# Folding the first attention of a two-attention vision block to 14 channel rows, on row groups of the array

**Profiler page.** How to read it: one execution, slowest core, us unless ns; L and a number is a source line. 1 busy time by engine, 2 the same in 40 slices (tenths; PEclk the granted TensorE clock), 3 DMA queues, 4 the chain that set the end, 5 groups by cost and what they waited for, 6 DMA issues and landing times.

```text
span 379.2 us, 7451 instructions; the slowest of 8 cores (362.1 to 379.2 us)
## 1 busy us (share of the span) xinstructions
PE 303.9 (80%) x2734; PEld 239.6 (63%) x2734; DVE 227.0 (60%) x500; ACT 188.8 (50%) x299; POOL 87.8 (23%) x104
## 2 busy tenths in 40 slices
PE   0137726398679899999999999999998899797864
PEld 0002515255557767878887888879787788576643
DVE  3552421372286774386985987768686767656822
ACT  6401203615124334627578486595866564557650
POOL 5116752543576511013020211000100102010000
PEclk9999999999995855999999999999999999999996
DMA  7999979969999621665735891870621701716000
GB/s 186 242 225 235 232 93 218 209 136 178 210 226 210 159 43 38 81 113 97 97 78 87 162 158 37 138 105 0 119 28 38 118 25 48 116 51 110 3 16 16
DMA packets 35321, 44.37 MB, mean 117 GB/s; under 512 B 11456, under 2 KB 32406, under 8 KB 35286
## 3 DMA queue, kind: packets, MB, share of 16 engines
q1 hardware_dynamic: 35286, 43.91, 59.4%
HBM read 35.42 MB, written 8.47 MB: 116 GB/s over the span
## 4 chain that ended last, share of the span: by engine, by line
PE 46%; DMA 16%; ACT 12%; SPq 10%; DVE 6%; issue 5%; POOL 3%; DVEq 0%; POOLq 0%
DMA xs<-in_x_dram 11%; SPq L592 8%; PE banks L1076 6%; PE banks L851 6%; PE banks L1159 6%; DMA kept<-pieces 4%; ACT stack L1171 4%; PE banks L962 3%; PE banks L824 3%; PE banks L1036 3%; PE banks L871 3%; PE banks L1074 3%; PE banks L874 2%; PE banks L1089 2%; POOL xs L730 2%
## 5 line engine op out<-in xcount | busy, mean ns | idle before, releaser
L824 PE MATMUL banks<-stack 104*128 104x197 bf16 (+2 forms) x384 | 49.6, 249 | 8.2 <-ACT stack L1171 4.5
L851 PE MATMUL banks<-stack 96*69 96x197 bf16 (+2 forms) x384 | 50.2, 256 | 2.2 <-DMA stack<-kept 0.6
L1374 DVE TENSOR_REDUCE part<-xs 112x14 f32<-112x896 f32 (+1 forms) x24 | 31.4, 1315 | 32.7 <-POOL xs L730 10.9
L824 PEld LDWEIGHTS banks<-stack 104*128 104x128 bf16 (+1 forms) x384 | 35.3, 112 | 14.6 <-ACT stack L1171 7.0
L851 PEld LDWEIGHTS banks<-stack 96*69 96x69 bf16 (+1 forms) x384 | 36.9, 113 | 11.4 <-issue 3.5
L1171 ACT ACTIVATE stack<-banks 8x788 bf16<-8x788 f32 x48 | 39.4, 821 | 7.9 <-PE banks L862 6.9
L740 POOL TENSOR_TENSOR pieces<-rest,pieces 128x591 bf16<-128x591 f32 x8 | 10.5, 1317 | 89.7 <-ACT pieces L1171 89.7
L827 PE MATMUL banks<-causal_t,ident_b 128*128 128x128 bf16 (+1 forms) x192 | 26.8, 228 | 0.0
L1171 ACT ACTIVATE pieces<-banks 128x591 bf16<-128x591 f32 x16 | 10.7, 667 | 32.0 <-PE banks L1089 15.4
L871 PE MATMUL banks<-p,va 128*32 128x197 f32 x384 | 24.8, 340 | 0.4 <-ACT p L1321 0.2
L1076 PE MATMUL banks<-wp,o_t 128*128 128x192 f32 x96 | 24.1, 396 | 0.0
(11 more groups left out here) (199 smaller groups left out, 721.6 us busy)
## 6 DMA issues: line engine op xcount, KB each, us to landing
xs<-in_x_dram SPq DMA_DIRECT2D x24, 784.0 KB, 13.0
stack<-kept SPq DMA_DIRECT2D x128, 73.9 KB, 4.7
kept<-pieces SPq DMA_DIRECT2D x48, 147.8 KB, 2.8
stack<-kept SPq DMA_DIRECT2D x32, 147.8 KB, 4.6
out_dram<-y SPq DMA_DIRECT2D x8, 96.0 KB
p<-in_L_ffn_Wqkv_dram SPq DMA_DIRECT2D x1, 432.0 KB
out_dram<-y SPq DMA_DIRECT2D x8, 51.8 KB
p<-in_L_attn_w_attn_dram SPq DMA_DIRECT2D x1, 288.0 KB
```

Source lines behind the costliest of these rows:

```text
L824: ins = pe.matmul(dst, key(i, n, h, KR)[:, k0:k1], query(i, n, h, KR)[:, queries:T], start=True, stop=(n == 1))
L851: ins = pe.matmul(bank[:, k, 0:nk], query(i, n, h, GR)[:, q0:q1], key(i, n, h, GR)[:, 0:nk], start=not first, stop=(not masked or (first a ...
L1374: return dve.tensor_reduce(part[i % 2][:, t, :], x_buffer(i, t)[:, 0:rows * IMG].rearrange("p (r j w) -> p j r w", r=rows, w=P), AX.XY, AL ...
```

**Timings so far.**

| | before |
|---|---|
| time, median of three | 382.26 us |
| profiled execution, span of its slowest core | 379.2 us (cores 362.1 to 379.2) |
| TensorE busy | 303.9 us, 80% |
| VectorE / ScalarE / GpSimd busy | 227.0 / 188.8 / 87.8 us |
| DMA moved | 44.37 MB, 35321 packets, 11456 of them under 512 B |
| chain that ended last | TensorE 46%, DMA 16%, ScalarE 12%, DMA issue queue 10% |

**Reference program.**

```python
pooled = x.reshape(64, 12, 14, 16, 14, 16).sum(axis=(3, 5))        # x: (64, 12, 224, 224) fp32
h = einsum('bcij,ce->bije', pooled, channel_weights).reshape(64, 196, 192)
h = concatenate([cls_tok, h], axis=1)                              # 197 tokens, 12 heads of 16
h = h + attn(layernorm(h))     # attention 1: qkv with bias, CAUSAL, scale 192**-0.5, projection
h = h + ffn(layernorm(h))      # attention 2: qkv + top-2-of-8 low-rank experts (rank 16, x2),
                               # full softmax, scale 16**-0.5, projection
```

**Modification.**

- Attention 1's scores are not taken from projected queries and keys. The start of the program folds, for each head, the 14-row query and key weights into one 14 x 14 matrix (`w_scores`). For each image `kq1` makes `keys`, and a score matmul multiplies `ptn` by `keys` in fp32 over 32 rows; four heads lie on the four row groups of 32 and write to four PSUM banks. `ptn` is held four times, one copy for each row group.
- The row maxima are turned and subtracted from spare rows of `ptn` (`ptm`, step `shifted1`), in place of the split maxima and three broadcasts by ScalarE. One mask matmul covers up to three heads.
- The values are `ptn` turned; values and output projection are folded (`w_values`). The residual and bias come in as 14 more rows of `o_t`, put there by GpSimd (`low_rows`, `residual`), in place of two matmuls.
- All DMA of attention 1's pieces is gone (80 of 160 stack transfers, 24 of 48 keeps).
- Operands with 13 to 104 rows are widened to 128 rows filled with zeros.
- ScalarE copies three PSUM results (`taken1`, `taken2`, `routed`) to SBUF, from which VectorE reads them. The router's selection uses match_replace in place of max_index and compares.
- Weight loads have longer runs and are placed near the start; x loads no longer count as steps of the queue. PSUM is one tensor from which steps take 1 to 4 neighbouring banks. All start times of PLAN are new.

```diff
-    "load0": (60, 640, 1421, 2130, 3369, 4199, 5515, 6096),
...
+    "load0": (419, 462, 1617, 3672, 5946, 6256, 7128, 8041),
...
-        pairs = [ctx.enter_context(nc.psum_tensor(f"banks{2 * n}_{2 * n + 1}", [128, 4 * SL], F32)) for n in range(N_PAIRS)]
...
+        psum = ctx.enter_context(nc.psum_tensor("banks", [128, 16 * SL], F32))
...
-        pt = [sb(f"pt{n}", [NQ, TP]) for n in range(PT_DEPTH)]
...
+        pt = [sb(f"pt{n}", [128, TP]) for n in range(PT_DEPTH)]
...
+        k_side = sb("k_side", [128, HT, 2 * RG])
+        qv_side = sb("qv_side", [128, 2, HT, 128])
+        w_scores = sb("w_scores", [2 * RG, HT, 128])
+        w_values = sb("w_values", [128, HT, D])
...
+        ptm = [sb(f"ptm{k}", [128, T]) for k in range(2)]
+        keys = [sb(f"keys{k}", [128, HT, T]) for k in range(2)]
...
-            "weights_c": [(nat_b[:, m, :].rearrange("p (e r) -> p e r", e=E), bm_src[m]) for m in range(6)],
-
-            "weights_d": [(nat_p[:, m, t, :, 0:DH], pr_src[m, :, t]) for m in range(2) for t in range(3)]
+            "weights_c": [(nat_b.rearrange("p e k r -> p e (k r)"), Bm.rearrange("e (p k) r -> p e (k r)", k=BK))],
+
+            "weights_d": [(nat_w, Wproj.rearrange("(m p) d -> p m d", p=GR))]
             + [(nat_p[:, m, 0, 0, DH:DH + 1], bproj.rearrange("(m p a) -> m p a", p=GR, a=1)[m]) for m in range(2)],
...
-                elif step == "keep_high1":
-
-                    sp.wait_ge(act_done, at(i, "high1"))
-                    sp.wait_ge(landed["stack_high1"], landed_at(i, "stack_high1", age=1))
-                    sp.dma_start(kept[0][0],
-                                 pieces[0][:, 0].rearrange("p m t -> p (m t)")).then_inc(landed["keep_high1"], 16)
...
-                elif step == "low1":
-
-                    pool.wait_ge(act_done, at(i, "middle1"))
-                    pool.wait_ge(landed["keep_low1"], landed_at(i, "keep_low1", age=1))
-                    pool.tensor_tensor(pieces[0][:, 2], rest[0][:], pieces[0][:, 1], ALU.subtract).then_inc(pool_done, 1)
...
+                elif step == "low_rows":
+
+                    pool.wait_ge(act_done, at(i, "pooled_rows"))
+                    pool.wait_ge(pool_done, at(i, before=("residual",), depth=2))
+                    pool.tensor_scalar(low[i % 2][:], pt[i % PT_DEPTH][0:RG, 0:T], low_rows[:, 0:1], None, ALU.mult).then_inc(pool_done, 1)
+                elif step == "residual":
+
+                    pool.wait_ge(dve_done, at(i, "heads1"))
+                    pool.wait_ge(pool_done, at(i, "low_rows"))
+                    pool.tensor_tensor(o_t[0][i % 2][0:RG, 0, 0:T], o_t[0][i % 2][0:RG, 0, 0:T], low[i % 2][:], ALU.add).then_inc(pool_done, 1)
...
+            def raw_groups(i, step, tile, thirds):
+
+                (q0, q1), nk, pitch = ((0, T0), T0, T0) if tile == 0 else ((T0, T), T, SL)
+                rows, n = q1 - q0, len(thirds)
+                banks_of = by_group(step, i, rows)
+
+                for x, t in enumerate(thirds):
+                    for j in range(HG):
+                        pe.matmul(banks_of[:, j, pitch * x:pitch * x + nk], ptn[i % 2][RG * j:RG * j + RG, q0:q1],
+                                  keys[i % 2][RG * j:RG * j + RG, t, 0:nk], start=(x == 0), stop=False)
+                for j in range(HG):
+                    late = banks_of[:, j, 0:pitch * n].rearrange("p (t k) -> p t k", t=n)[:, :, q0:nk]
+                    ins = pe.matmul(late, ident_b[0:rows, 0:rows], causal[0:rows, 0:rows].unsqueeze(1).broadcast_to([rows, n, rows]),
+                                    start=False, stop=True)
+                ins.then_inc(pe_done, 1)
+
+            def shifted_groups(i, step, tile, thirds):
+
+                (k0, k1), pitch = ((0, T0), SL) if tile == 0 else ((T0, T), T1)
+                banks_of = by_group(step, i, k1 - k0)
+                for x, t in enumerate(thirds):
+                    for j in range(HG):
+                        rows = slice(RG * j, RG * j + RG)
+                        pe.matmul(banks_of[:, j, pitch * x:pitch * x + T - k0], keys[i % 2][rows, t, k0:k1], ptm[i % 2][rows, k0:T],
+                                  start=(x == 0), stop=False)
+                w, n = k1 - k0, len(thirds)
+                for j in range(HG):
+                    early = banks_of[:, j, 0:pitch * n].rearrange("p (t q) -> p t q", t=n)[:, :, 0:w]
+                    ins = pe.matmul(early, ident_b[0:w, 0:w], causal_t[0:w, 0:w].unsqueeze(1).broadcast_to([w, n, w]),
+                                    start=False, stop=True)
+                ins.then_inc(pe_done, 1)
+
...
+                elif step == "fold_scores":
+
+                    claim(i, step, after=("sides", "masks"))
+                    pe.matmul(place(step, i)[0:2 * RG, 0:HT * 128], row_sel[:, RG:3 * RG], key_ones[:], start=True, stop=False)
+                    for t in range(HT):
+                        ins = pe.matmul(place(step, i)[0:2 * RG, 128 * t:128 * t + 128], k_side[:, t, :], qv_side[:, 0, t, :],
+                                        start=False, stop=(t == HT - 1))
+                    ins.then_inc(pe_done, 1)
+                elif step == "fold_values":
+
+                    claim(i, step, after=("sides",))
+                    wait_weights(pe, "weights_a")
+                    pe.wait_ge(pool_done, at(0, "masks"))
+                    for t in range(HT):
+                        ins = pe.matmul(place(step, i)[:, SL * t:SL * t + D], qv_side[:, 1, t, :], wp1[:, t, :], start=True, stop=(t > 0))
+                        if t == 0:
+                            pe.matmul(place(step, i)[:, 0:D], low_sel[:], h0_w[0:NQ, :], start=False, stop=True)
+                    ins.then_inc(pe_done, 1)
+                elif step == "kq1":
+
+                    claim(i, "kq1", after=("scaled",))
+                    pe.wait_ge(act_done, at(0, "scores_fold"))
+                    for t, r in ((0, 0), (2, RG), (1, 0)):
+                        ins = pe.matmul(place("kq1", i)[:, SL * t:SL * t + T], w_scores[r:r + RG, t, :], ptn[i % 2][r:r + RG, 0:T],
+                                        start=True, stop=True)
+                    ins.then_inc(pe_done, 1)
+                elif step == "vt1":
+
+                    claim(i, "vt1", after=("scaled",))
+                    for t in range(2):
+                        ins = pe.transpose(place("vt1", i)[:, 16 * t:16 * t + NQ], ptn[i % 2][0:NQ, 128 * t:128 * t + 128], ident[0:NQ, 0:NQ])
+                    ins.then_inc(pe_done, 1)
+                elif step == "mx1_0":
+
+                    claim(i, "mx1_0", after=("keys1",))
+                    pe.wait_ge(pool_done, at(0, "masks"))
+                    raw_groups(i, "mx1_0", 0, (0, 1, 2))
...
+                elif step == "mt1":
+
+                    claim(i, "mt1", after=("max1_0", "max1_1", "max1_2"))
+                    pe.wait_ge(pool_done, at(0, "masks"))
+                    for t, (a, b) in enumerate(((0, T0), (T0, T))):
+                        ins = pe.transpose(place("mt1", i)[:, a:b], max_cols[0:b - a, t].rearrange("p j c -> p (j c)"), ident[0:b - a, 0:b - a])
+                    ins.then_inc(pe_done, 1)
+                elif step == "st1_0":
+
+                    claim(i, "st1_0", after=("shifted1",))
+                    shifted_groups(i, "st1_0", 0, (0, 1))
...
-                        pe.matmul(place("out1", i)[:, SL * tt:SL * tt + D], pt[i % PT_DEPTH][:, tok], h0_w[0:NQ, :], start=True, stop=False)
                         for t in range(3):
-                            ins = pe.matmul(place("out1", i)[:, SL * tt:SL * tt + D], o_t[0][i % 2][:, t, tok], wp1[:, t, :],
-                                            start=False, stop=(t == 2))
+                            ins = pe.matmul(place("out1", i)[:, SL * tt:SL * tt + D], o_t[0][i % 2][:, t, tok], w_values[:, t, :],
+                                            start=(t == 0), stop=(t == 2))
...
-                elif step == "v1":
-
-                    claim(i, "v1", after=("scaled",))
-                    pe.wait_ge(act_done, at(0, "folded"))
-                    for t in range(2):
-                        ins = pe.matmul(place("v1", i)[:, SL * t:SL * t + D], ptn[i % 2][:, 128 * t:128 * t + 128], w1[0:NQ, 2 * D:3 * D],
-                                        start=True, stop=True)
-                    ins.then_inc(pe_done, 1)
...
+                elif step == "keys1":
+
+                    act.wait_ge(pe_done, at(i, "kq1", before=SCORES[0], depth=2))
+                    copy(keys[i % 2][:], tiles("kq1", i)[:, 0:HT, 0:T])
+                elif step == "values1":
+
+                    act.wait_ge(pe_done, at(i, "vt1", before=("av1",)))
+                    act.wait_ge(dve_done, at(0, "clears"))
+                    copy(va[0][:, :, 0, 0:NQ], place("vt1", i)[:, 0:32].rearrange("p (t c) -> p t c", c=16)[:, :, 0:NQ])
...
+                elif step == "taken1":
+
+                    act.wait_ge(pe_done, at(i, "av1"))
```

(219 more changed lines are left out.)

677 lines of the change are left out of this document (312 added, 365 removed), and 266 rows, old and new, of tables (PLAN, SLOTS, STEPS).

**After the run.** The edit saved 8.8% of the run time.

The kernel after takes 347.42 us against 383.12 us of the kernel before beside it: 35.7 us less, a ratio of 0.9125 (95% interval 0.8997 to 0.9252). One of the four executions of the kernel after took 371.3 us, with the four cores of one die at a granted clock of 0.83 to 0.87, the other three 347.2 to 347.5 us; the ratios here leave such disturbed executions out.

The account below looks back on a forecast made before the run. The prediction took TensorE to set the pace once work flows, with idle time at the start; 382 - 10 (TensorE work) - 14 (start) = 358 us, 8 times in 10 between 340 and 380 us.

Parts of the forecast that it names:

- TensorE sets the pace once the work flows: Middle of the kernel: TensorE bounds the time, busy 39.71 of 40 us between 160 and 200 us.
- The start: First 80 us, with 44 us of idle TensorE time: less DMA traffic and longer, earlier weight loads take 14 us back.
- the 12.3 us wait for the stacks: Start of the kernel: TensorE waits 12.3 us for the attention stacks; attention 1 no longer goes through DRAM.
- The score matmuls: Attention 1, per image: 48 fp32 matmuls about 3 us, masks 2, weight loads perhaps 1, against 5.4 before; no gain or loss.
- the forecast's other side: Attention 1's scores: row groups do not overlap, 9 us more per image, near 420 us; half overlap 385; slower: 0.13.
- The folded projection: Projection, residual and values: two fp32 matmuls dropped, values projection shrunk; about 1.2 us less per image, 10 us over eight.
- The ScalarE copies: Added copies on ScalarE, against three broadcasts and two copies removed: they cost nothing on the path.

**Why the prediction was right, and where its sizes were off.**

The forecast was 358 us, between 340 and 380, faster with a chance of 0.82; it took 347.4 us. The way and the range were right; the gain was 35.7 us where 24 were forecast.

**The main cause, with its number.** On the slowest core 18.4 us of the gain are TensorE's idle time, most of it at the start. Weight loads in 64-byte runs held the one DMA issue queue for 27 us, and attention 1's first pieces went through DRAM behind the first of them. The kernel before with only these two taken away (loads in long runs, attention 1's transfers left out) took 362.5 us, 18.6 us less than the 381.1 us beside it. Its TensorE was idle for 56.2 us, as in the kernel after (56.9) and not as before (75.3); the means over the eight cores say the same, 56.6, 58.9 and 70.0 us. The other 15.0 us are TensorE's busy time: about 8 us less work at full clock, and about 7 us less lost to the lower clock (an estimate, below). The kernel after with the four small fp32 matmuls of the residual and values put back took 367.6 us, 20.2 us more; the change pays 8 us of that saving for its score matmuls.

**The step "TensorE sets the pace once the work flows": right.** 2.0 us of added matmuls per image (16 us) cost 20.2 us, and running the score matmuls one after another cost 134.7 us.

**The start, forecast at 14 us: right in kind, too small.** The idle time fell by 18.4 us. The step that was mis-sized took 14 us, near the 12.3 us wait for the stacks, as what the queue cost. That wait was only the last of a chain: long runs alone gave 7.8 us (373.3 us), leaving out attention 1's transfers alone 12.2 us (368.8 us), both 18.6 us. The short-run loads stood in the list of issues (6 of 48 KB and 6 of 24 KB), with no sum of the time for which they held the queue; the timeline of the queue has it, 14.65 and 12.41 us. The Trainium skill, page "DMA: Bandwidth & Descriptors", section "Specifications", asks for at least 512 bytes in a transfer for line rate; here the same bytes took 14.65 us to issue in 64-byte runs and 0.43 us in 3072-byte runs, so the trace agrees that short runs are dear, though what it shows is time at the issue queue and not the rate of the transfer.

**The start did not help as far as it moved.** The first scores came 31.7 us earlier (40.9 for 72.6 us), and the idle time of the first 80 us fell by 20.7 us. From 160 to 320 us TensorE idles 6.8 us more than before, in gaps that mostly ScalarE ends; in the stretches left (80 to 160 us, and after 320 us) it idles 4.5 us less, so the net is 18.4. With its new order the kernel after idles no less than with the two edits on the queue alone. The order was not tried by itself, so what it gives or costs stays open.

**The score matmuls, forecast at neither gain nor loss: nearly right.** Row groups overlap: 12 fp32 matmuls of 128 columns pass in 0.91 us on four row groups and in 2.87 us on one. All 48 cost 4.2 us against 13.2, a factor of 3.1. The Trainium skill, page "TensorEngine Tiling (Array Packing)", section "Theoretical Speedup", gives up to 4 times for a dimension of at most 32; the trace stays below that. With the masks, 6.4 us stand against 5.4 us before: 1.0 us more per image, 8 us in all, which the forecast left out as equal. The fear behind the forecast's other side was that the groups would not overlap. Its price of 9 us per image is what the kernel with all heads on one row group shows (13.2 less 4.2 us), but its sum was wrong: eight times 9 us on top of 358 are 430 us and not 420, and half of that gives 394 and not 385. That kernel took 482.1 us, since it was also granted less clock (0.837 on average in place of 0.922).

**The folded projection, forecast at 1.2 us per image: mis-sized.** It is 2.0 us: 1.3 us in the output projection (3.26 to 1.98 us) and 0.7 us in the values. So 16 us are saved and 8 us paid, a net of 8 us where the forecast had 10.

**The clock, which the forecast left out.** That leaves 7 of the 15 us of busy time. They go with the lower of TensorE's two levels (1.2 and 2.4 GHz). This is worked out from the traces; no run isolates it. Before, matmuls still passed at half speed at 104 us: four values matmuls took 0.66 us (104.33 to 104.99), against 0.33 us at 244 us.

```profile
104.33 0.88 PE L871 MATMUL banks<-p,va 128*32 128x197 f32 x8
104.99 0.46 PE L874 MATMUL banks<-p,va 69*32 69x69 f32 x8
```

After, the first twelve score matmuls of 128 columns took 1.60 us at 43 us (43.06 to 44.66) against 0.91 at full clock, but from 46.05 us four of 197 columns took 0.55 us, near the 0.50 of full clock.

```profile
43.06 1.67 PE L858 MATMUL banks<-keys,ptn 32*128 32x128 f32 x24
44.66 1.46 PE L862 MATMUL banks<-causal,ident_b 128*128 128x384 bf16 x4
```

So TensorE reached the upper level some 60 us earlier: after 28.9 us of busy time where it had been 56.7, busy for 16.8 of the last 20 us where it had been 14.8. Both kernels then had stretches at a granted clock of 0.50: before, 0.50 to 0.83 in the windows from 110 to 160 us; after, 0.50 from 50 to 70 us, and from 90 us on mostly 0.83 to 1.00. As an estimate, I price each kind of TensorE instruction at what it costs at full clock later than 170 us in the same run. The busy time of the slowest core is then 273 us of work and 31 us lost to the lower level before, 267 and 22 us after; the means over the eight cores are 275 and 24 before, 266 and 18 after. In the kernel with the four small matmuls put back it is 281 and 30 us, so the 20 us are 14 us more work and 8 us more lost to the lower level, with 2.7 us less idle time. Why the kernel after loses less to the lower level stays open. The earlier rise alone does not bring it: the kernel with only the two edits on the queue reached the upper level at 62 us and still lost 28 us on its slowest core (22 on average), in later stretches at a granted clock of 0.50.

**The ScalarE copies, forecast as free.** TensorE waits 0.6 us for the copies of the values' results in all. The copies were not taken away alone, nor was the router's new selection, so their own worth is not shown.

**What to carry to other kernels.**

Sum the time for which each kind of load holds its issue queue, not only the last wait that it causes: twelve short-run weight loads held it for 27 us, and one transfer in long runs for each of the two arrays was worth about 8 us. Where one engine is busy 39 of 40 us, price every small instruction by the distance of two starts; four fp32 matmuls of 14 rows per image were worth 20 us of 367. Where a contraction has 32 rows or less, try four row groups with four banks: the 48 score matmuls passed 3.1 times faster here than on one.

**What the runs showed that was not expected.**

- More work cost clock as well: with the score matmuls on one row group TensorE was busy 40.00 of 40 us at a granted clock of 0.63 and 39.76 at 0.67, and about 51 of the 134.7 us are clock. A full window alone does not bring it: the kernel before was busy 39.71 of 40 us at a granted clock of 1.00. What separates the two is not shown.
- Two causes on one queue seem to be worth less together than apart: the first scores came 6.8 us earlier with long runs alone, 9.9 us without attention 1's transfers alone, and 13.8 us with both. The times do not settle it: 7.8, 12.2 and 18.6 us by the medians, 9.4, 13.5 and 16.5 us by the ratios, each known to 4 to 6 us.
- Putting the first weights at the head of the queue brought nothing (365.4 for 362.5 us). VectorE's own order had two poolings ahead of the step that reads them, and the zeroing moved with them gave TensorE a wait of 7.3 us of its own.
